# One product that nobody reads in each of the last 44 attention heads, in place of two

**Trace summary.** One profiled execution on the slowest core, in us unless ns is written; L12 is line 12 of the kernel. 1 busy time (PEld: TensorE's weight loads), 2 busy tenths in 40 slices (PEclk: granted clock), 3 DMA queues, 4 the chain that ended last, 5 costly groups with the idle time before them and its releaser, 6 DMA issues. The chain is left out here.

```text
span 1692.8 us, 25998 instructions
## 1 busy us (share of the span) xinstructions
PE 1559.7 (92%) x7985; PEld 1276.0 (75%) x7986; DVE 1205.6 (71%) x2226; ACT 872.2 (52%) x1548; POOL 659.8 (39%) x585
## 2 busy tenths in 40 slices
PE   6999986879993888899999999999999999999998
PEld 5796672368882777778888888788788788788787
DVE  6656878636665689767777767767777776876876
ACT  4455332134432357565665665666655655656653
POOL 2453156688805642520540521612613603604400
PEclk9998999889996999999999999999999999999999
DMA  6995012168843211000100201101101101001001
GB/s 197 272 324 220 13 69 96 62 212 258 256 138 118 79 47 75 1 15 32 56 14 32 69 1 51 50 0 50 50 0 50 50 13 56 31 13 56 32 13 51
DMA packets 74493, 136.38 MB, mean 81 GB/s; under 512 B 8592, under 2 KB 52176, under 8 KB 74256
## 3 DMA queue, kind: packets, MB, share of 16 engines
q1 hardware_dynamic: 40544, 92.76, 16.8%
q10 hardware_dynamic: 27696, 25.51, 4.7%
q0 software_dynamic: 6144, 16.79, 3.1%
HBM read 90.93 MB, written 44.11 MB: 80 GB/s over the span
## 5 line engine op out<-in xcount | busy, mean ns | idle before, releaser
L1356 DVE TENSOR_TENSOR gU<-ps,gU 128x512 f32<-128x512 f32 x384 | 255.5, 687 | 72.1 <-PE ps L2568 51.5
L1349 DVE TENSOR_TENSOR eL<-eF,eH 128x512 fp32r<-128x512 f32 x256 | 192.2, 751 | 155.2 <-ACT eH L1830 155.2
L2043 POOL TENSOR_TENSOR cL<-cR,cH 128x384 fp32r<-128x384 f32 x192 | 210.9, 1124 | 225.2 <-ACT cH L1734 225.2
L1814 ACT ACTIVATE gU<-ps 128x512 f32<-128x512 f32 x384 | 223.4, 595 | 100.0 <-PE ps L2568 88.5
L1830 ACT ACTIVATE eH<-eF 128x512 fp32r<-128x512 f32 x256 | 161.3, 630 | 167.9 <-DVE eF L1344 167.5
L2568 PE MATMUL ps<-xTH,cH 128*128 128x512 f32 x512 | 202.6, 396 | 9.3 <-DVE gU L1356 5.3
L2568 PE MATMUL ps<-xTH,cL 128*128 128x512 f32 x512 | 199.9, 390 | 0.0
L2568 PE MATMUL ps<-xTL,cH 128*128 128x512 f32 x512 | 199.9, 390 | 0.0
L2588 PE MATMUL ps<-eH,cH 128*128 128x512 f32 x480 | 186.8, 389 | 0.0
L2588 PE MATMUL ps<-eH,cL 128*128 128x512 f32 x480 | 186.8, 389 | 0.0
L1825 ACT ACTIVATE gU<-gU 128x512 f32<-128x512 f32 x192 | 121.4, 632 | 125.5 <-DVE gU L1356 124.5
(11 more groups left out here) (439 smaller groups left out, 3424.3 us busy)
## 6 DMA issues: line engine op xcount, KB each, us to landing
cR<-in_w SPq DMA_DIRECT2D x32, 768.0 KB, 4.1
slots_in<-eS SPq DMA_DIRECT2D x16, 768.0 KB, 10.5
eS<-in_wr SPq DMA_DIRECT2D x32, 384.0 KB, 3.9
xl<-slots_in ACTq DMA_DIRECT2D x48, 256.0 KB, 3.6
slots_out<-yo ACTq DMA_DIRECT2D x48, 256.0 KB, 2.9
cwB<-expert_weights SPq DMA_DIRECT2D x16, 512.0 KB, 3.4
k_parts<-parts SPq DMA_DIRECT2D x8, 512.0 KB, 5.8
q_parts<-parts SPq DMA_DIRECT2D x8, 512.0 KB, 3.9
```

Of the source, the lines that this page charges most:

```text
L1349: dve.tensor_tensor(eL[:, b, :], eF[:, b, :], f32(eH[:, b, :]), ALU.subtract).then_inc(block_low, 1)
L1356: dve.tensor_tensor(to[:, :], ps[:, 2 + half, :], to[:, :], ALU.add).then_inc(half_summed, 1)
L1814: act.activation(to[:, :], ps[:, half, :], ACT.Identity).then_inc(snap_done, 1)
L2043: last = pool.tensor_tensor(cL[c][:, cols_], cR[c][:, cols_], f32(cH[c][:, cols_]), ALU.subtract)
```

**Timings so far.**

- median of three runs: 1699.09 us
- the profiled execution: its time, its span: 1694.57 us, 1692.8 us
- PE busy over the span: 1559.7 us (92%)
- DVE, ACT, POOL busy: 1205.6, 872.2, 659.8 us
- the 64 heads: about 47.5 to 149.7 us of the span
- the last 44 of them: about 79 to 149.7 us
- products of L2064, 128 x 384 bf16, in the whole kernel: 174, 326 ns each at the median

**Task.**

```python
log_f_cum = cumsum(log_sigmoid(fg), -1)
log_D = where(ltr, log_f_cum[..., :, None] - log_f_cum[..., None, :] + ig[..., None, :], -inf)
D = exp(log_D - max(log_D))
C = (qh @ kh.T / sqrt(dh)) * D
h = C / (maximum(abs(sum(C, -1)), exp(-max_log_D)) + 1e-6) @ vh
```

**Modification.** In the heads from 20 on, `spare` is called with a count of 1 in place of 2. The first 20 heads keep 4. The product goes to a PSUM bank that the next two products overwrite, so its value reaches no output.

```diff
-                spare(2 + i % 2, 4 if i < FILLED else 2)
+                spare(2 + i % 2, 4 if i < FILLED else 1)
```

**Predicted.** TensorE was taken to bound the heads at full clock: 44 x 0.16 = 7.1 us won, 1.5 us of it going back into waits, leaves 5.6 us, so 1693.5 us, with 1689 to 1702 as the range.

**After the run.** The kernel needs nearly the same time, 0.45% less.

| kernel | median us (runs) | ratio to before | 95% interval |
|---|---|---|---|
| before | 1699.61 (22) | 1 | |
| one product in place of two | 1693.36 (22) | 0.9955 | 0.9944 to 0.9967 |

That is 7.6 us less by the ratio (5.6 to 9.5 us) and 6.3 us less by the medians. One of the 22 runs of the changed kernel took 1735.13 us at a mean clock of 0.942, against 0.965 to 0.969 in the others; it is left out of the ratio, as is one of 1728.03 us among the ten of the kernel whose VectorE waits later, and neither has a trace. Runs of one kernel spread by some 8 to 15 us, and the profiled executions are single ones of that spread: 1694.57 us before and 1689.39 us after, both under their medians. So their spans, 1692.8 and 1687.6 us, are not a second measurement of the gain; the traces are compared stretch by stretch.

What follows compares the result with a forecast made beforehand.

Steps and rivals of the forecast that it cites:

- The cost of one product, read from the distance of two heads: In the last 44 heads: 0.16 us per product, from 1.80 us with four and 1.48 with two; 7.1 us in all.
- The part that goes back into waits: In three heads of each batch VectorE's work exceeds the new pace; about 0.3 us a batch, 1.5 us in all, is lost.
- The work of a loaded head: In three heads of each batch VectorE also makes Cm and a subtraction: about 1.5 us with small neighbours, over 1.32 us.
- The slack between the end of Cm and the next scores: In the heads, scores waiting for Cm's buffer start 0.37 us after Cm; this was to shrink to some 0.2 us.
- The phases behind the heads follow by as much, and the zero stores end about with the heads: Behind the heads: phases start earlier by the 5.6 us left; zero stores, with the same bytes, still end about with the heads.
- The clock as the way to the other side: Inside the heads the clock could fall to 1.2 GHz with less work; about 1715 us; slower by over 0.2% given 0.18.
- The price given for it with one product: If the clock fell inside the heads: about 1.9 us a head, about 1715 us with most of the 44 heads so.
- The rival that the gain is the clock behind the heads: From the experiments: gain from full clock behind the heads, not pace; three products stay within 4 us of before; no chance given.
- The sum: Whole program: 7.1 us from the products, 1.5 us back into waits, 5.6 us left, so 1693.5 us.

Runs made afterwards that it cites:

- the kernel whose VectorE waits later: Against the changed kernel, VectorE waits for the zero stores just ahead of the filter's rows, not at once behind the last head; 1692.74 us, ratio to before 0.9964.
- two kernels with the full clock there and without this hold-up: Against the kernel before: three products in each of the last 44 heads, 1705.18 us; one product a head and 44 in a block behind the heads, 1702.55 us.

**Why the prediction was right, and where it missed.**

**The cause.** TensorE sets the pace of the heads, and each product that nobody reads lies on that path with 0.16 us. With two of them a head takes 1.48 us, with one 1.31 us, with three 1.63 us. From the scores of head 20 to those of head 63 the traces show 63.56, 57.22 and 70.24 us; that is 6.3 us less for one product fewer and 6.7 us more for one more, and the whole program took 7.6 us less (5.6 to 9.5) and 5.4 us more (2.4 to 8.7). With the 44 products run in one block behind the heads, the block took 7.3 us and the program was back at the time of before (ratio 1.0015, 0.9997 to 1.0032), though the heads kept the faster pace. So it is TensorE's time ahead of the filter's products that was won. That VectorE and ScalarE were done with the heads earlier did not show in the time.

**The cost of one product, read from the distance of two heads** (0.16 us, 7.1 us in all): right. The matmul's own duration, 326 ns at the median, would have doubled it, since the ends of matmuls overlap.

**The part that goes back into waits** (1.5 us in all, as VectorE has about 1.5 us of work in three heads of eight against a pace of 1.32 us): mis-sized, and for the most part for another reason. The work of a loaded head was put too high: from start to start VectorE took 1.31 us for Cm with the subtraction and its small neighbour, since its instructions overlap in the record, and most loaded heads kept the pace of 1.31 us. The slack between the end of Cm and the next scores fell at the same head from 0.37 to 0.20 us, as forecast. Together the 43 periods lost 0.7 us of the 7.0 us. Some 0.5 us of it is one head, where a small VectorE operation took 0.95 us in place of 0.18 us beside a GpSimd one, which the forecast did not have; TensorE waited 0.34 us for Cm there.

**The phases behind the heads follow by as much, and the zero stores end about with the heads**: this step missed. The stores ended near 149 us, some 6 us behind the last Cm at 142.9 us, and VectorE waited 6.07 us for them where before it had not waited. From the filter's first product to the turned rows it then took 12.24 us; two kernels with the full clock there and without this hold-up took 8.50 us, so the wait cost 3.7 us in this execution. The kernel before took 11.58 us over the same stretch, with TensorE at half clock in the filter's products, 3.1 us more than 8.50. The two nearly cancel; the filter's products started 5.9 us earlier, and the end of the program came forward by 5.2 us between the profiled executions. With that wait moved behind the row work the kernel took 1692.74 us, the changed one 1693.36 us: no difference clear of the spread.

**The clock as the way to the other side**: named rightly, and it did not fall in the heads of the profiled execution with one product. One product fewer still, and it does: with none the clock went to 1.2 GHz four heads in, a head took 2.16 us, and the kernel 1724.51 us. The price given for it with one product, 1.9 us a head and 1715 us, was too low, as a head without any product already took 2.16 us. Two executions of kernels with one product a head, 1735.13 us at a mean clock of 0.942 and 1728.03 us at 0.945, look like this case: the kernel without the product has 0.940 to 0.943. They are 2 of the 42 executions with one product a head, against none of the 57 with two or three. No trace shows where their clock fell, so this is a likely reading and not shown. The Trainium skill, "TensorE: Matmul & The Clock Gate", section "HAM oscillation — how this bites in real kernels", puts the fall of the clock down to gaps in which TensorE is idle; this trace agrees only in part, since the one gap was 0.66 us, some 2.3 us ahead of the fall, and the clock then stayed down over 55.00 us without any.

**The rival that the gain is the clock behind the heads.** In the profiled executions the clock fell to 0.50 during the filter's first products before the change and stayed at 1.00 after it, worth 2.8 us by their durations (3.98 and 3.78 us against 2.98 and 2.00 us). It does not carry the result. Among executions with the same mean granted clock of 0.967 the medians are 1701.16 us with two products, 1692.95 us with one and 1706.22 us with three; at 0.969 they are 1697.49, 1689.1 and 1704.33 us. These are groups of three to six executions.

**The sum.** 5.6 us were forecast, 1693.5 us; the median is 1693.36 us. That they are this close is in part luck: the waits in the heads were put 0.8 us too high, and the wait behind the heads was not in the sum. The ratio says 7.6 us, of which 6.3 us are seen in the heads. The rest is inside the interval, and single executions differ more than that in when the clock falls; it stays open.

**What to carry to other kernels.**

Price a filler product by the distance between two rounds with it and without it, not by its own duration, and ask whether its engine sets the pace. It may still be worth its time: here the step from two to one brought 7.6 us and the step from one to none lost 31 us by the medians, so the last step must be measured and not continued from the slope. Count the rare slow executions too, as the fastest setting may be close to the fall of the clock. When a stage gets shorter, look at transfers that used to finish inside it: their wait turns up behind it.

**What the runs showed of the hardware.**

- A TensorE that shows as busy without a gap is not thereby at full clock. With no filler the stretch from 110 to 165 us had 55.00 of 55.00 us busy at a granted clock of 0.50, in heads of two score products, two for the exponent and six of 34 columns with their weight loads; with one 384-column product a head, 20.00 of 20.00 us were busy at 1.00. The Trainium skill, "TensorE: Matmul & The Clock Gate", section "What's actually happening", has the same two levels, 1.2 and 2.4 GHz, and the traces show those two.
- VectorE's L733, which reads the tile den twice, took 0.95 us in place of 0.18 us: it started at 84.90 us during a GpSimd operation (84.77 to 85.82 us) and ended at 85.85 us, just behind it. The Trainium skill, "SBUF — State Buffer", section "SBUF: two separate sides", says that VectorE with two SBUF inputs and a GpSimd operation that reads SBUF exclude each other for a whole instruction; this trace agrees.
- The same code behind the heads runs at either clock from one execution to the next: 24 products of L2179 took 6.78 us in one and 12.41 us in another.
